# Cross-attention and expert layer on one core: where a unit's small transposes stand, and which engine makes the normalised rows

## The chip, the cores and the metric

One core of a Trainium2 chip runs the whole layer in one launch. The metric is device time in microseconds (us). Before the change three timed runs gave 1860.56, 1864.15 and 1864.39 us, median 1864.15. The profile is one more execution, with a time of its own.

## The reference, cut to what matters

```
x = x + xattn(layernorm(x), ctx)          # x (32, 112, 512), ctx (32, 375, 128), 16 heads
x = x + moe(layernorm(x))                 # 64 experts, top 8, capacity 64

xattn:  kv   = rope(ctx)                                  # (b, 375, 128)
        q_r  = per head, three weights folded into one    # (b, 16, 112, 64), then with W_kr 128 wide
        attn = softmax(q_r . k_r)                         # rows of 375
        out  = (attn @ kv) @ w_kc_kv @ Wo                 # summed over 16 heads
moe:    logits = n @ router_w.T ; top 8 of softmax ; per expert silu(x w1) * (x v1) @ w2
```

## The kernel before, in words

The program has four parts: weights are folded, queries are projected, then comes the attention of 32 batches (some 300 to 1510 us of the span), and last the placement and the experts. The change is in the attention alone.

A batch has 16 heads of 112 query rows, 1792 rows in all, and the rows of four batches are cut into 14 **units** of 512 rows (four blocks of 128). The loop body `body_steps` lists the steps of 14 units; it runs eight times over (`head`, six passes of `body`, `last`). Every engine walks this same list and does its own part of each step, so the list is the program order on all of them; semaphores order engine against engine. Two batches take 7 units, and the pattern repeats every 7.

The stages of a batch overlap: in the slot of unit t TensorE computes, in this order,

- `scores` of unit t, four blocks j = 0 to 3, three matmuls each, and between them
- `out`: the output projection of unit t-3, three to six heads spread over the four blocks, three matmuls each, summed for a batch in PSUM bank 7;
- after block 2 `ctx`, the product of probabilities and turned keys of unit t-2 (nine matmuls, bank 6);
- at the end `tr`, twelve transposes of the probabilities of unit t-1, four to each of the banks 3, 4 and 5.

VectorE takes the maximum of each scores block (`negmax`), then the reciprocal of the row sums (`rinv`), the low halves of each fp32 value that is split in two (`probTl`, `ctxTl`, `kvTl`, `kvl`), and the batch's small work. ScalarE computes the exponentials (`prob`), and the high halves (`probTh`, `ctxTh`, `kvTh`). Pool multiplies the probabilities by `rinv` (L707), rotates keys (`rope`), and splits the next unit's queries (`qpTl`, L712).

Each batch brings these steps besides, in this order over three units: `ln2a` (sum x, its statistics on VectorE, the power -0.5 on Pool into `rs2`), `ln2b` (the normalised rows `n2w`), `n2tr` (TensorE turns `n2w`, ScalarE copies the result to `n2T`), one unit later `logits` (router product, in a bank of the scores ring of three) and `route` (top 8, weights, counts, on VectorE). Keys come a unit ahead: `rope`, then `kvtr` (TensorE turns the keys) and `kvsplit`.

In the steps of one pass `ln2b` and `n2tr` stand in units 0, 3, 7 and 10, `logits` and `route` in units 1, 4, 8 and 11, `kvtr` in units 2, 6, 9 and 13, and the sum `x` with `ln2a` in units 2, 6, 9 and 13. `n2tr` and `kvtr` take their bank from the ring of 3, 4, 5 that `tr` uses. The lines that matter: `n2w` is written on Pool at L686, turned at L1152, and the keys are turned at L1160. All products of scores, `ctx` and `out` are issued at L1284, the helper `split`.

Of the kernel before, what the change touches and what calls it, by code (L numbers as in the profile page):

```python
# [10 lines left out]
ALU = mybir.AluOpType  # L11
# [65 lines left out]
def body_steps(first, last):  # L77


    s = []  # L80
    for t in range(NU + (5 if last else 0)):

        def has(n):
            return n < NU and not (first and n < 0)

        def batch_at(lag):
            found = [i for i in range(-2, GB) if last_unit(i) + lag == t and not (first and i < 0)]
            return found[0] if found else None

        def keys_at(lag):  # L90
            found = [i for i in range(1, GB + 1) if 14 * i // BLK - lag == t and not (last and i == GB)]
            return found[0] if found else None

        summed, normed, routed = batch_at(3), batch_at(4), batch_at(5)
        heads = heads_of(t - 3) if has(t - 3) else []
        if keys_at(2) is not None:
            s.append(("rope", keys_at(2)))
        if normed is not None:
            s.append(("ln2b", normed))
        for j in range(BLK):  # L100
            if t < NU:
                s += [("scores", (t, j)), ("exp", (t, j))]
            if j == 1 and (t + 1 < NU or not last):
                s.append(("qsplit", t + 1))
            if j == 2:
                if keys_at(1) is not None:
                    s += [("kvtr", keys_at(1)), ("kvsplit", keys_at(1))]
                if normed is not None:
                    s.append(("n2tr", normed))
                if routed is not None:  # L110
                    s.append(("logits", routed))
            s += [("out", (t - 3, *heads[k])) for k in range(j * len(heads) // BLK, (j + 1) * len(heads) // BLK)]
            if j == 2 and has(t - 2):
                s.append(("ctx", t - 2))
            if j == 3 and t < NU:
                s += [("rinv", t), ("norm", t)]
        if routed is not None:
            s.append(("route", routed))
        if summed is not None:
            s.append(("ln2a", summed))  # L120
        for c in range(LB):
            if has(t - 1):
                s.append(("tr", (t - 1, c)))
    return s


# [40 lines left out]
class Banks:  # L167
# [8 lines left out]
    def region(self, name, steps, times):  # L176
        count = [0] * 8
        self.turn_s = self.turn_t = 0

        def put(key, bank):  # L180
            self.at[(name, *key)] = (bank, self.total[bank] + count[bank], bank)
            count[bank] += 1

        loop = name in ("head", "body", "last")

        def s_bank():
            self.turn_s += 1
            return (self.turn_s - 1) % (NS if loop else 4)

        def t_bank():  # L190
            self.turn_t += 1
            return T0 + (self.turn_t - 1) % NT if loop else 4 + (self.turn_t - 1) % 2

        for kind, n in steps:
            if kind == "scores":
                put((kind, *n), s_bank())
            elif kind in ("fa", "fo", "logits"):
                put((kind, n, 0), s_bank())
            elif kind == "qr" or kind == "ntr" and name == "fold":
                put((kind, n, 0), ACC + n % 2)  # L200
            elif kind == "qp":
                for j in range(2):
                    put((kind, n, j), n % 2 * 2 + j)
            elif kind == "tr":
                put((kind, *n), t_bank())
            elif kind in ("kvtr", "ntr", "n2tr", "fb"):
                put((kind, n, 0), t_bank())
            elif kind == "ctx":
                put((kind, n, 0), ACC)
            elif kind == "out" and n[2] == 0:  # L210
                put((kind, n[1], 0), OUT)
            elif kind == "bank":
                put((kind, *n), n[1])
        for key, (bank, n, _) in list(self.at.items()):
            if key[0] == name:
                self.at[key] = (bank, n, count[bank])
        self.start[name] = (self.total, count)
        self.total = [a + times * c for a, c in zip(self.total, count)]
# [17 lines left out]
def attention_then_experts(nc, x, ctx, cos_t, sin_t, ident_t, steps_t, cols_t, iota_t, wquery, wkrT, woutput, routerT,  # L236
# [36 lines left out]
    with stack:  # L273
# [221 lines left out]
        def batch(g, i):  # L495
            return g * GB + i
# [158 lines left out]
        def _(pool):  # L655
# [13 lines left out]
            def step(region, g, kind, n):  # L669
                if kind == "ln1a":  # L670
                    b, u = ln1_batch(region, g, n)
                    pool.wait_ge(ln1_step, 3 * b + 3)
                    nc.gpsimd.tensor_tensor(rs1[:, u:u + 1], ve1[:, :], cols[0:S, 2:3], ALU.pow).then_inc(ln1_rstd, 1)  # L673
                elif kind == "ln2a":
                    b = batch(g, n)
                    pool.wait_ge(ln2_step, 3 * b + 3)
                    nc.gpsimd.tensor_tensor(rs2[:, n % 2:n % 2 + 1], ve2[:, :], cols[0:S, 2:3], ALU.pow
                                            ).then_inc(ln2_rstd, 1)
                elif kind == "ln2b":
                    b = batch(g, n)  # L680
                    u = n % 2
                    seen, stored = counted(pool, b + 1), counted(pool, 16 * b + 16 * u + 16)
                    pool.wait_ge(cst_in, 16 * 6)
                    pool.wait_ge(ln2_rstd, seen)
                    pool.wait_ge(rows_out[1 - u], stored)
                    nc.gpsimd.tensor_scalar(n2w[:, 0:D], x2[u][:, :], mv2[:, u, 0:1], rs2[:, u:u + 1],  # L686
                                            ALU.subtract, ALU.mult).then_inc(n2_done, 1)
                elif kind == "rope":
                    b = batch(g, n)
                    u = n % 2  # L690
                    pool.wait_ge(kv_in[u], b * 8 - u * 8 + 16)
                    if region != "fold":
                        pool.wait_ge(kv_split, b)
                    else:
                        pool.wait_ge(colb_made, 1)
                        pool.wait_ge(cst_in, 16 * 6)
                    half = DC // 2
                    src, rot = kvin[u], kvr
                    nc.gpsimd.tensor_tensor(rot[:, :, 0:half], src[:, :, half:], sin[:, :, 0:half], ALU.mult)
                    nc.gpsimd.tensor_tensor(rot[:, :, half:], src[:, :, 0:half], sin[:, :, half:], ALU.mult).then_inc(rope_step, 1)  # L700
                    pool.wait_ge(rope_step, 2 * b + 1)
                    nc.gpsimd.tensor_tensor(src[:, :, :], src[:, :, :], cos[:, :, :], ALU.mult).then_inc(rope_step, 1)
                    pool.wait_ge(rope_step, 2 * b + 2)
                    nc.gpsimd.tensor_tensor(rot[:, :, :], rot[:, :, :], src[:, :, :], ALU.add).then_inc(rope_done, 1)
                elif kind == "norm":
                    pool.wait_ge(rinv_done, g * NU + n + 1)
                    nc.gpsimd.tensor_tensor(prob[n % 2][:, :, :], prob[n % 2][:, :, :],  # L707
                                            rinv[:, n % 2, :].rearrange("s (h l) -> s h l", l=1).broadcast_to([P, BLK, L]),
                                            ALU.mult).then_inc(norm_done, 1)
                elif kind == "qsplit":  # L710
                    pool.wait_ge(q_upper, g * NU + n + 1)
                    nc.gpsimd.tensor_tensor(qpTl[n % 2][:, :], qpf[n % 2][:, :], qpTh[n % 2][:, :].bitcast(F32), ALU.subtract  # L712
                                            ).then_inc(q_split, 1)
                elif kind == "route":
                    b = batch(g, n)
                    pool.wait_ge(rt_step, RS * b + 7)
                    nc.gpsimd.tensor_copy(counts[:, bass.ds(b, 1), :], run[:, :].rearrange("s (a e) -> s a e", a=1)
                                          ).then_inc(count_done, 1)
# [172 lines left out]
        def _(dve):  # L891
            def step(region, g, kind, n):
# [56 lines left out]
                elif kind == "ln2a":  # L949
# [9 lines left out]
                    nc.vector.bn_aggr(mv2[:, u, :], st2[:, :]).then_inc(ln2_step, 1)  # L959
                    dve.wait_ge(ln2_step, 3 * b + 2)  # L960
                    nc.vector.tensor_scalar(ve2[:, :], mv2[:, u, 1:2], EPS, None, ALU.add).then_inc(ln2_step, 1)
                elif kind == "logits":
                    b = batch(g, n)
                    bank, m = plan.use(region, turn(region, g), "logits", n)
# [486 lines left out]
```

## Time and profile before

| | |
|---|---|
| median of 3 runs | 1864.15 us |
| the profiled execution: time, span | 1860.1 us, 1858.3 us |
| PE busy, instructions | 1613.5 us (87%), 8677 |
| DVE busy | 967.8 us (52%) |
| ACT busy | 758.0 us (41%) |
| POOL busy | 745.3 us (40%) |
| mean granted TensorE clock | 0.947 of full speed |

The time of an execution is 1.8 us more than its span. PE is TensorE, DVE VectorE, ACT ScalarE. In the timeline views a start is in us from the span's start, the next number is the duration, and the bracket at a row's end tells how long the engine sat idle before it and which instruction ended that. Matmuls are pipelined: the next one starts some 0.16 us before the modelled end of the one ahead.

### The profile page before, as it was taken

The numbers are of one execution on the slowest core, as the hardware profiler recorded it, in microseconds if no ns is written. First come the engines' busy times: TensorE is split into PE (matmuls) and PEld (weight loads), VectorE is DVE, ScalarE is ACT, GpSimd is POOL, SyncE is SP. The second block draws the span as 40 slices with busy tenths as digits, with TensorE's granted clock in tenths as the row PEclk, the third lists the DMA queues.
The fourth block names the chain that finished last, engine by engine and source line by source line (L and its number), as shares of the span: only waits on it lengthen the run. The fifth ranks groups of instructions, "written<-read, shape, count | busy, mean of one in ns | idle before, by whom it ended". The sixth has DMA issues, their size and how long they took to land. (4 is left out here: it accounts for less than half of the span.)

```text
span 1858.3 us, 27650 instructions
## 1 busy us (share of the span) xinstructions
PE 1613.5 (87%) x8677; PEld 1243.6 (67%) x8677; DVE 967.8 (52%) x2221; ACT 758.0 (41%) x1895; POOL 745.3 (40%) x588
## 2 busy tenths in 40 slices
PE   7999998999899989998899899988999867777776
PEld 5777777877777777777777777777777653333332
DVE  3556655556556556565556655655556543223232
ACT  2333335545545545455454545454545411111111
POOL 1000003645545455455554544545545402232232
PEclk9999999999999999999999999999999968888888
DMA  7545443114111111111111111111121037889985
GB/s 266 185 149 174 148 170 107 33 58 154 43 46 56 53 48 43 50 56 47 43 51 59 43 48 47 53 53 42 43 58 44 27 119 235 275 298 298 286 272 144
DMA packets 78703, 205.58 MB, mean 111 GB/s; under 512 B 8491, under 2 KB 34373, under 8 KB 71429
## 3 DMA queue, kind: packets, MB, share of 16 engines
q1 hardware_dynamic: 68702, 184.92, 30.5%
q0 software_dynamic: 7264, 18.09, 4.3%
q10 hardware_dynamic: 2630, 1.43, 0.3%
q8 instruction: 32, 0.52, 0.1%
q14 instruction: 75, 0.61, 0.1%
HBM read 150.52 MB, written 53.90 MB: 110 GB/s over the span
## 5 line engine op out<-in xcount | busy, mean ns | idle before, releaser
L707 POOL TENSOR_TENSOR prob<-prob,rinv 128x1500 f32<-128x1500 f32 x112 | 301.0, 2688 | 395.2 <-DVE rinv L917 395.1
L787 ACT ACTIVATE prob<-bank,negmax 128x375 f32<-128x375 f32 x448 | 256.3, 575 | 417.1 <-DVE negmax L912 417.1
L928 DVE TENSOR_TENSOR ctxTl<-bank,ctxTh 128x512 fp32r<-128x512 f32 (+1 forms) x128 | 78.2, 622 | 321.7 <-ACT ctxTh L799 321.7
L912 DVE TENSOR_REDUCE negmax<-bank 128x1 f32<-128x375 f32 x448 | 224.6, 539 | 16.4 <-PE bank L1284 9.1
L1284 PE MATMUL bank<-w_oh,ctxTh 128*112 128x512 f32 x512 | 215.9, 422 | 9.9 <-DVE x L947 9.8
L922 DVE TENSOR_TENSOR probTl<-bank,probTh 125x512 fp32r<-125x512 f32 x336 | 211.0, 684 | 17.4 <-ACT probTh L794 17.4
L712 POOL TENSOR_TENSOR qpTl<-qpf,qpTh 128x512 fp32r<-128x512 f32 x112 | 144.1, 1286 | 163.7 <-ACT qpTh L816 163.7
L1284 PE MATMUL bank<-w_ol,ctxTh 128*112 128x512 f32 x512 | 205.9, 402 | 0.0
L1284 PE MATMUL bank<-w_oh,ctxTl 128*112 128x512 f32 x512 | 205.7, 402 | 0.0
L794 ACT CAST probTh<-bank 125x512 fp32r<-125x512 f32 x336 | 173.9, 595 | 1.2 <-PE bank L1237 1.2
L1237 PEld LDWEIGHTS bank<-ident,prob 128*125 128x125 f32 x1344 | 163.7, 187 | 11.7
L1284 PE MATMUL bank<-kvTh,qpTh 128*128 128x376 f32 x448 | 160.0, 357 | 6.7 <-POOL qpTl L712 4.7
L1237 PE MATMUL bank<-ident,prob 128*125 128x128 f32 x1344 | 164.9, 272 | 0.0
L1284 PE MATMUL bank<-probTh,kvh 125*128 125x512 f32 (+1 forms) x384 | 149.4, 389 | 0.0
L1284 PE MATMUL bank<-kvTh,qpTl 128*128 128x376 f32 x448 | 149.2, 333 | 0.0
L1284 PE MATMUL bank<-kvTl,qpTh 128*128 128x376 f32 x448 | 149.0, 333 | 0.0
L1284 PE MATMUL bank<-probTl,kvh 125*128 125x512 f32 (+1 forms) x384 | 144.3, 376 | 0.0
L1284 PE MATMUL bank<-probTh,kvl 125*128 125x512 f32 (+1 forms) x384 | 140.9, 367 | 0.0
L750 POOL DMA_INDIRECT out_rows<-ysum,si x32 | 51.1, 1596 | 206.5 <-DMA out_rows<-ysum,si 188.9
L799 ACT CAST ctxTh<-bank 128x512 fp32r<-128x512 f32 (+1 forms) x128 | 67.5, 542 | 150.4 <-PE bank L1284 150.4
L1284 PEld LDWEIGHTS bank<-w_oh,ctxTl 128*112 128x112 f32 x512 | 91.3, 178 | 30.5
L673 POOL TENSOR_TENSOR rs<-ve,cols 112x1 f32<-112x1 f32 x32 | 18.5, 577 | 225.3 <-DVE ve L902 225.3
(144 smaller groups left out, 3004.1 us busy)
## 6 DMA issues: line engine op xcount, KB each, us to landing
w13s<-in_w SPq DMA_DIRECT2D x32, 1536.0 KB, 8.3
qp_rows<-qst SPq DMA_DIRECT2D x32, 896.0 KB, 4.2
qpf<-qp_rows SPq DMA_DIRECT2D x96, 256.0 KB, 2.7
w2s<-in_w SPq DMA_DIRECT2D x32, 768.0 KB, 10.6
f_q<-in_wquery SPq DMA_DIRECT2D x16, 544.0 KB, 3.9
n_rows<-n2w SPq DMA_DIRECT2D x32, 252.0 KB, 2.4
xs<-in_x SPq DMA_DIRECT2D x32, 224.0 KB, 4.3
x<-in_x SPq DMA_DIRECT2D x32, 224.0 KB, 2.6
```

The costliest lines, as they stand in the source:

```text
L673: nc.gpsimd.tensor_tensor(rs1[:, u:u + 1], ve1[:, :], cols[0:S, 2:3], ALU.pow).then_inc(ln1_rstd, 1)
L707: nc.gpsimd.tensor_tensor(prob[n % 2][:, :, :], prob[n % 2][:, :, :], rinv[:, n % 2, :].rearrange("s (h l) -> s h l", l=1).broadcast_to([P ...
L712: nc.gpsimd.tensor_tensor(qpTl[n % 2][:, :], qpf[n % 2][:, :], qpTh[n % 2][:, :].bitcast(F32), ALU.subtract).then_inc(q_split, 1)
L750: nc.gpsimd.indirect_dma_start(out, bass.IndirectOffsetOnAxis(ap=si[:, k % RING:k % RING + 1], axis=0), ysum[k % 2][:, :], None, compute_o ...
L787: nc.scalar.activation(prob[n % 2][:, j, :], banks[bank][:, 0:L], ACT.Exp, bias=negmax[:, n % 2, j:j + 1], accum_out=rsum[:, n % 2, j:j + ...
L794: nc.scalar.copy(probTh[:, j, :], banks[bank][0:LP, :]).then_inc(prob_upper, 1)
L799: last = nc.scalar.copy(ctxTh[:, c:c + w], banks[bank][:, at:at + w])
L912: nc.vector.tensor_reduce(negmax[:, n % 2, j:j + 1], banks[bank][:, 0:L], AX.X, ALU.max, negate=True).then_inc(max_done, 1)
L922: nc.vector.tensor_tensor(probTl[:, j, :], banks[bank][0:LP, :], probTh[:, j, :].bitcast(F32), ALU.subtract).then_inc(free[bank], 1)
L928: last = nc.vector.tensor_tensor(ctxTl[:, c:c + w], banks[bank][:, at:at + w], ctxTh[:, c:c + w].bitcast(F32), ALU.subtract)
L1237: last = nc.tensor.transpose(banks[bank][0:LP, j * P:(j + 1) * P], prob[n % 2][:, j, c * LP:(c + 1) * LP], ident[:, :])
L1284: mm = nc.tensor.matmul(dst, a, b, start=first and k == 0, stop=last and k == len(todo) - 1)
```

## The change

The step list and two places that follow it are changed:

1. `ln2b` moves from the head of its unit to behind the third maximum (block 2), ahead of `ctx`, and VectorE makes `n2w` instead of Pool, with the same operands.
2. `n2tr` moves from block 2 to the end of the unit, behind `tr`.
3. `kvtr` and `kvsplit` move from block 2 of a unit to the end of the unit ahead, behind `tr` (the lag is 2 instead of 1), so to units 1, 5, 8 and 12 of a pass.
4. `logits` moves from block 2 to block 1 of its unit, so in the ring of three score banks it comes ahead of scores 2 instead of behind.
5. In the loop `n2tr` and `kvtr` use bank 6 (`ACC`), the bank of `ctx`, instead of one of the ring of `tr`.

```diff
             s.append(("rope", keys_at(2)))
-        if normed is not None:
-            s.append(("ln2b", normed))
         for j in range(BLK):
             if t < NU:
                 s += [("scores", (t, j)), ("exp", (t, j))]
             if j == 1 and (t + 1 < NU or not last):
                 s.append(("qsplit", t + 1))
-            if j == 2:
-                if keys_at(1) is not None:
-                    s += [("kvtr", keys_at(1)), ("kvsplit", keys_at(1))]
-                if normed is not None:
-                    s.append(("n2tr", normed))
-                if routed is not None:
-                    s.append(("logits", routed))
             s += [("out", (t - 3, *heads[k])) for k in range(j * len(heads) // BLK, (j + 1) * len(heads) // BLK)]
+            if j == 2 and normed is not None:
+                s.append(("ln2b", normed))
+            if j == 1 and routed is not None:
+                s.append(("logits", routed))
             if j == 2 and has(t - 2):
                 s.append(("ctx", t - 2))
...
         for c in range(LB):
             if has(t - 1):
                 s.append(("tr", (t - 1, c)))
+        if normed is not None:
+            s.append(("n2tr", normed))
+        if keys_at(2) is not None:
+            s += [("kvtr", keys_at(2)), ("kvsplit", keys_at(2))]
...
                     put((kind, n, j), n % 2 * 2 + j)
             elif kind == "tr":
                 put((kind, *n), t_bank())
-            elif kind in ("kvtr", "ntr", "n2tr", "fb"):
+            elif kind in ("kvtr", "n2tr") and loop:
+                put((kind, n, 0), ACC)
+            elif kind in ("kvtr", "ntr", "fb"):
                 put((kind, n, 0), t_bank())
             elif kind == "ctx":
                 put((kind, n, 0), ACC)
...
-                elif kind == "ln2b":
-                    b = batch(g, n)
-                    u = n % 2
-                    seen, stored = counted(pool, b + 1), counted(pool, 16 * b + 16 * u + 16)
-                    pool.wait_ge(cst_in, 16 * 6)
-                    pool.wait_ge(ln2_rstd, seen)
-                    pool.wait_ge(rows_out[1 - u], stored)
-                    nc.gpsimd.tensor_scalar(n2w[:, 0:D], x2[u][:, :], mv2[:, u, 0:1], rs2[:, u:u + 1],
-                                            ALU.subtract, ALU.mult).then_inc(n2_done, 1)
...
+                elif kind == "ln2b":
+                    b = batch(g, n)
+                    u = n % 2
+                    seen, stored = counted(dve, b + 1), counted(dve, 16 * b + 16 * u + 16)
+                    dve.wait_ge(cst_in, 16 * 6)
+                    dve.wait_ge(ln2_rstd, seen)
+                    dve.wait_ge(rows_out[1 - u], stored)
+                    nc.vector.tensor_scalar(n2w[:, 0:D], x2[u][:, :], mv2[:, u, 0:1], rs2[:, u:u + 1],
+                                            ALU.subtract, ALU.mult).then_inc(n2_done, 1)
```

On TensorE, in unit 0 of a pass of the loop body, the rows run before as follows: the last scores block ahead of `ctx` (its three matmuls write bank 2), the turning of the rows `n2w` into bank 3, one `out` head (bank 7) and then `ctx`.

```order
L1284 MATMUL bank2<-kvTh0,qpTh0 128x376
L1284 MATMUL bank2<-kvTl0,qpTh0 128x376
L1284 MATMUL bank2<-kvTh0,qpTl0 128x376
L1148 REGISTER_ALU
L1150 ISA
L1152 MATMUL bank3<-ident,n2w 128x112 x4
L1284 MATMUL bank7<-w_oh,ctxTh 112x512
L1284 MATMUL bank7<-w_ol,ctxTh 112x512
L1284 MATMUL bank7<-w_oh,ctxTl 112x512
```

After the change the same engine, at the end of the same unit, has the twelve transposes of the probabilities, then the rows, and then the first scores block of unit 1.

```order
L1238 MATMUL bank3<-ident,prob1 125x128 x4
L1238 MATMUL bank4<-ident,prob1 125x128 x4
L1238 MATMUL bank5<-ident,prob1 125x128 x4
L1149 REGISTER_ALU
L1151 REGISTER_ALU
L1153 MATMUL bank6<-ident,n2w 128x112 x4
L1227 REGISTER_ALU
L1285 MATMUL bank1<-kvTh0,qpTh1 128x376
```

The four transposes of `n2w` have moved by `out`, `ctx`, a scores block, two `out` heads and `tr`, and from bank 3 to bank 6.

On VectorE, at the head of the same unit, the three maxima are now followed by the new instruction and only then by the low half of `ctx`; before, `ctxTl` stood right behind the third maximum.

```order
L904 TENSOR_REDUCE negmax<-bank0 128x1
L903 REGISTER_ALU
L904 TENSOR_REDUCE negmax<-bank1 128x1
L904 TENSOR_REDUCE negmax<-bank2 128x1
L234 ISA
L961 TENSOR_SCALAR n2w<-x20,mv2,rs2 112x512
L918 ISA
L920 TENSOR_TENSOR ctxTl<-bank6,ctxTh 128x512
```

So one instruction of 112 x 512 elements has been put between two that were neighbours.

On VectorE at the border of units 1 and 2, where `route` has just ended, before: the low halves of the probabilities, three maxima of unit 2, and then the keys.

```order
L922 TENSOR_TENSOR probTl<-bank3,probTh 125x512
L911 REGISTER_ALU
L912 TENSOR_REDUCE negmax<-bank0 128x1
L912 TENSOR_REDUCE negmax<-bank1 128x1
L912 TENSOR_REDUCE negmax<-bank2 128x1
L937 REGISTER_ALU
L938 TENSOR_TENSOR kvTl1<-bank4,kvTh1 128x375
L933 TENSOR_TENSOR kvl1<-kvr,kvh1 125x384
L926 REGISTER_ALU
L928 TENSOR_TENSOR ctxTl<-bank6,ctxTh 128x512
```

After, the keys stand ahead of the three maxima, and they read bank 6.

```order
L914 TENSOR_TENSOR probTl<-bank5,probTh 125x512
L929 REGISTER_ALU
L930 TENSOR_TENSOR kvTl1<-bank6,kvTh1 128x375
L925 TENSOR_TENSOR kvl1<-kvr,kvh1 125x384
L903 REGISTER_ALU
L904 TENSOR_REDUCE negmax<-bank0 128x1
L904 TENSOR_REDUCE negmax<-bank1 128x1
L904 TENSOR_REDUCE negmax<-bank2 128x1
L918 REGISTER_ALU
L920 TENSOR_TENSOR ctxTl<-bank6,ctxTh 128x512
```

The two key instructions have moved ahead by three maxima, and `kvTl` is now what releases the bank that `ctx` of unit 2 writes.

## Rows read from the trace of the kernel before

**Rows 1.** The page's busy time of each engine over the span

```profile
PE 1613.5 (87%) x8677; PEld 1243.6 (67%) x8677; DVE 967.8 (52%) x2221; ACT 758.0 (41%) x1895; POOL 745.3 (40%) x588
```

**Rows 2.** Waits over the span: us in total, times, longest us

```profile
PE bank L1152 <- POOL n2w L686: 93.7, 32, 4.9
...
PE bank L1276 <- ACT prob L787: 11.4, 15, 0.8
...
PE bank L1284 <- DVE x L947: 9.8, 15, 0.8
...
PE bank L1160 <- DVE probTl L922: 9.1, 17, 0.7
```

**Rows 3.** One pass of the loop in windows: us, busy per engine, clock, DMA

```profile
505.00:655.00 150.00, 134.43 (x733) 112.94 (x732) 87.55 (x188) 75.38 (x200) 79.14 (x57) 0.98 0.17 50
```

**Rows 4.** Timeline of PE around the turning of the rows, units 0 and 3

```profile
391.72 1.01 PE L1152 MATMUL bank<-ident,n2w 112*128 112x112 f32 x4 [3.10 <-POOL n2w L686]
...
581.48 0.33 PE L1284 MATMUL bank<-kvTh,qpTl 128*128 128x376 f32 x1
584.37 0.60 PE L1152 MATMUL bank<-ident,n2w 112*128 112x112 f32 x4 [2.56 <-POOL n2w L686]
...
587.58 0.33 PE L1284 MATMUL bank<-kvTh,qpTh 128*128 128x376 f32 x1
...
617.35 1.00 PE L1152 MATMUL bank<-ident,n2w 112*128 112x112 f32 x4 [3.25 <-POOL n2w L686]
...
621.97 0.34 PE L1284 MATMUL bank<-kvTh,qpTh 128*128 128x376 f32 x1
...
1443.52 1.01 PE L1152 MATMUL bank<-ident,n2w 112*128 112x112 f32 x4 [3.10 <-POOL n2w L686]
```

**Rows 5.** Windows behind a first and a second stall (clock third from the end)

```profile
584.37:587.58 3.21, 3.21 (x17) 2.67 (x18) 0.11 (x1) 1.95 (x6) 1.29 (x1) 1.00 0.00 0
617.35:620.29 2.94, 2.94 (x10) 2.40 (x11) 0.00 (x0) 0.57 (x2) 1.11 (x1) 0.50 0.16 33
```

**Rows 6.** Timeline of POOL in the unit of the second stall

```profile
615.14 2.08 POOL L686 TENSOR_SCALAR n2w<-x,mv,rs 112x512 f32<-112x512 f32 x1 [0.17 <-issue]
617.19 1.27 POOL L712 TENSOR_TENSOR qpTl<-qpf,qpTh 128x512 fp32r<-128x512 f32 x1
```

**Rows 7.** DVE tensor_scalar instructions: one group (busy, mean ns), then timelines of POOL and DVE

```profile
L906 DVE TENSOR_SCALAR xs<-xs,mv,rs 112x512 f32<-112x512 f32 x32 | 17.4, 544 | 2.4 <-POOL rs L673 0.7
...
600.47 2.69 POOL L707 TENSOR_TENSOR prob<-prob,rinv 128x1500 f32<-128x1500 f32 x1 [2.72 <-DVE rinv L917]
...
600.94 2.27 DVE L980 TENSOR_SCALAR mask<-rest 112x64 f32<-112x64 f32 x1
...
1498.66 0.20 DVE L980 TENSOR_SCALAR mask<-rest 112x64 f32<-112x64 f32 x1
```

**Rows 8.** Timeline of DVE in the unit of the second stall

```profile
614.52 1.45 DVE L912 TENSOR_REDUCE negmax<-bank 128x1 f32<-128x375 f32 x3
622.79 0.69 DVE L928 TENSOR_TENSOR ctxTl<-bank,ctxTh 128x512 fp32r<-128x512 f32 x1 [6.82 <-ACT ctxTh L799]
```

**Rows 9.** Timelines of PE, then DVE, where keys are turned behind route

```profile
603.50 0.33 PE L1284 MATMUL bank<-kvTh,qpTl 128*128 128x376 f32 x1
604.39 0.54 PE L1160 MATMUL bank<-ident,kvr 125*128 125x125 f32 x3 [0.56 <-DVE probTl L922]
...
605.47 0.40 PE L1284 MATMUL bank<-probTh,kvh 125*128 125x512 f32 x1
...
605.44 1.45 DVE L912 TENSOR_REDUCE negmax<-bank 128x1 f32<-128x375 f32 x3
608.71 0.55 DVE L938 TENSOR_TENSOR kvTl<-bank,kvTh 128x375 fp32r<-128x375 f32 x1 [1.81 <-ACT kvTh L807]
```

**Rows 10.** Timeline of PE in the tail, behind the last scores

```profile
1484.34 1.01 PE L1152 MATMUL bank<-ident,n2w 112*128 112x112 f32 x4 [3.42 <-POOL n2w L686]
...
1506.82 1.01 PE L1152 MATMUL bank<-ident,n2w 112*128 112x112 f32 x4 [4.94 <-POOL n2w L686]
```

## The prediction, as it was put on record before the result was known

> **What bounds the kernel now.** The first thing to read is the busy time of the engines: TensorE 87% of the span, VectorE 52%, Pool 40% [rows 1]. In one pass of the loop, cut out by a window of 150 us, TensorE is busy 134.4 us, VectorE 87.6, Pool 79.1 [rows 3]. So in the attention TensorE works nearly without a break, and only an edit that takes away a break of TensorE, or makes one, moves the end. The second view is therefore the waits, for rows in which PE stands on the left. One stands far ahead: the turning of the normalised rows waits for Pool's `n2w` 32 times, 93.7 us in all; the next three, for a score bank, for `x` and for the turned keys, come to 11.4, 9.8 and 9.1 us [rows 2]. The third view, the timeline of TensorE, shows what stands behind the wait. In unit 0 the third scores block's last matmul starts at 581.48 and the turning at 584.37, with 2.56 us of idle shown; in unit 3 3.25 us are shown, and 3.10 us at 391.72 and at 1443.52 [rows 4]. Between those two lie 1051.8 us; the pattern of two batches (7 units, two stalls) therefore takes 75.1 us and fills these 14 times, so 15 long stalls and, of the 32, 15 of the shorter kind; the two left over are in the tail [rows 10].
>
> The fourth view is the clock by windows. Behind the shorter stall TensorE ran at 1.00 of full speed, its 2.4 GHz; behind the longer one at 0.50, its 1.2 GHz, for the next 2.94 us [rows 5]. The same work, from the turning to the fourth scores block, took 587.58 - 584.37 = 3.21 us in the one case and 621.97 - 617.35 = 4.62 us in the other [rows 4]: a long stall costs another 1.41 us after it has ended.
>
> **What the change does, part by part.**
>
> The stall itself. Pool makes the rows only behind its multiplication of the unit before, in 2.08 us, and TensorE comes to them in the middle of the unit [rows 6]. After the change they are wanted at the end of the unit, later by an `out`, a `ctx`, a scores block, up to two `out` and twelve transposes, and are made in the middle. VectorE's price for such an instruction is 0.54 us, from the layer norm of the projection, which has the same shape and operand kinds [rows 7]. Where does it lie? In unit 3 the three maxima run from 614.52 to 615.97 and the next instruction, `ctxTl`, starts at 622.79 after 6.82 us of idle [rows 8]. Of that idle the stall and the slow clock go, 3.4 and some 1.3 us, so about 2 us are left, and 0.54 fits into them. If that cover were gone, 30 times 0.54 would be 16 us on VectorE, and even then TensorE would see it only through the maxima. VectorE now waits in that place for Pool's `rs2` and for the store of the batch before, and `ctxTl` and the fourth maximum queue behind it. Before, Pool stood 0.17 us there without a wait shown [rows 6]; the place is one that comes three maxima later. So all stalls in the loop go. 93.7 less the two of the tail (3.42 and 4.94) is 85.3 us shown for 30; the shown idle starts at the modelled end of the matmul ahead, 0.16 us later than the next could start (2.89 us from start to start in unit 0, less 0.17 for a scores matmul, against 2.56 shown), so 30 x 0.16 = 4.8 us more. The slow clock gives back 15 x 1.41 = 21.2 us. The sum is 111.3 us.
>
> The tail. At 1484.34 the stall shown is 3.42, the transposes again take 1.01 instead of 0.60 us, and the same account gives 3.42 + 0.16 + 1.4 = 5.0 us. At 1506.82 nothing else is left for TensorE to do; there only the instruction gets shorter, 2.08 to 0.54, so 1.5 us [rows 6, 7, 10].
>
> The keys. Their three transposes are moved with their evictions, not multiplied. Their wait on a bank of the `tr` ring goes, but `kvTl` now releases the bank of `ctx`. Behind `route` this shows: the scores matmul ahead of the turning starts at 603.50 and would be followed at 603.67; the turning came at 604.39, so TensorE lost 0.72 us; `ctx` started at 605.47 [rows 9]. Without that loss it would come to `ctx` at 604.75. VectorE is through with the low halves of the probabilities when the maxima start, at 605.44; now the 0.55 us of `kvTl` stand there, until 605.99 [rows 9]. So `ctx` waits 1.2 to 1.3 us where 0.72 was lost. In the other key unit of seven no `route` stands ahead; there the wait is between nothing and the same 1.3, I take 0.7, as VectorE is late there by less. The maxima come 1.1 us later than now (`kvTl` and `kvl`), and the exponentials with them, but the fourth scores block, which needs the bank of the first exponential, stands behind the nine matmuls of `ctx`.
>
> The router product. Its wait of 0.75 us per pattern (11.4 over 15 [rows 2]) was for the first exponential. The second scores-ring bank behind it is now taken by scores 2, so the same wait moves to scores 2, which stands one step later in the program now that the product is ahead of it, and the wait is shorter. Between nothing and the old 0.75, I take 0.2 us for one of the two such units and 0.25 us for the other. Bank 6 must have been left by `ctxTl` before the rows are turned: that ends at 623.48, 1.5 us behind the start of the fourth scores block at 621.97 [rows 4, 8]; the block (3 x 0.17), an `out` and twelve transposes (four take 0.60) stand between, over 2.3 us, so I take nothing. For the wait on `x`, 0.65 us now, I take 0.35, as VectorE no longer has the keys ahead of it, and for `ctx` behind a `route` without keys 0.3.
>
> Together these waits show 11.4 + 9.8 + 9.1 = 30.3 us now, 2.0 per pattern, and with 3 x 0.16 us 2.5. After: 1.3 + 0.7 + 0.2 + 0.25 + 0.35 + 0.3 = 3.1. Net 0.6 us per pattern, 15 x 0.6 = 9 us lost. The bounds: nothing of the new (gain 37) and each of the five places at the 1.3 us of the worst (6.5 per pattern, loss 60).
>
> Sum: 111.3 + 5.0 + 1.5 - 9 = 108.8 us. The profiled execution took 1860.1 us, so 1751.3; it lies 4.05 us under the median of the runs, so the same sum from the median is 1755.3. I say 1753 us.
>
> **A rule that speaks against it.** The instruction `mask`, on VectorE, takes 0.20 us at 1498.66, but 2.27 us from 600.94, and that is until 603.21, just behind the end of Pool's multiplication at 603.16 [rows 7]. It is of the same kind as the new one: a tensor_scalar from SBUF to SBUF. The Trainium skill, "SBUF — State Buffer", section "Who interferes with whom", says that VectorE in its two-port modes and GpSimd hold a pair of ports exclusively, and that whichever comes second blocks for the whole instruction of the other. By that rule, on which the trace agrees, the new instruction could stand behind a Pool instruction; what that would make of the time is the first rival.
>
> **The rivals.**
>
> *Held by Pool.* The new instruction waits for `rs2`, which Pool makes behind its multiplication, so the 2.69 us of that can't be what holds it. What can is `qpTl`, 1.27 us [rows 6, 7]: it starts after ScalarE's cast of the queries, which comes after the second exponential, about when the third maximum ends. Held for the whole of it, `n2w` takes 1.8 instead of 0.54 us. Of the 2 us of cover this still fits in unit 3, and just not where less is left. With all 1.27 on the path 30 times, 38 us of the gain go: 1791 us.
>
> *The cover was for all.* During the stalls VectorE and ScalarE caught up, and a TensorE without stalls meets them late at several places of each unit. VectorE's 87.6 of 150 us speak against it, its order speaks for it: maximum, exponential, reciprocal, low halves, next maximum is a chain through two engines. If each of 7 units loses 0.5 us more than I took, 15 x 3.5 = 52 us go: 1805 us.
>
> *The stall moves.* The change would not do what it says if the turned rows waited as long in their new place, for bank 6 or for the rows. Then only the clock and the tail would differ, 1840 to 1865 us. Against it: between the third maximum and the new place stand `ctx`, a scores block, `out` and `tr`, against 0.54 us for the rows.
>
> *Slower.* `ctx` waits for bank 6 behind `kvTl`, and `kvTl` behind `route`, whose `mask` is held by Pool. If in both key units of a pattern this grows, it eats the gain of 111.3/15 = 7.4 us where each wait is over 3.7 us more than lost there now; with 5 us each it would be 15 x 2.6 = 39 us slower, 1903 us. The 1.3 us from the rows above stand against it.
>
> **How the numbers follow.** My forecast, 1735 to 1770 us, has 0.70: it holds while the waits that I put at 3.1 us per pattern are from 1.9 to 4.2 (15 x 1.2 = 18 us less, 15 x 1.1 = 17 us more). Held by Pool 0.08, cover for all 0.13, stall moves 0.04, slower 0.05. The likeliest case gives 1753. Eight in ten lie from 1737 to 1797, which takes in the first rival and most of the second. No change is what lies within 0.2%, 3.7 us, about what a measurement of this kernel can tell. Faster holds the first three cases and a part of the fourth, 0.92; same 0.03; slower 0.05.
>
> **What would show it.** In the waits of after, the row of the turned rows for their maker is gone or under 5 us. The transposes of `n2w` take 0.6 us everywhere, and the clock in the loop is 1.00. The pattern takes 67 to 69 us, not 75.1. `n2w` on VectorE has a mean of 0.54 us; near 1.8 is the first rival. `ctx` has a new wait for `kvTl` of 1.2 to 1.3 us, once per pattern, and a shorter one. The prediction is wrong if waits of TensorE for exponentials or `probTl` sum to over 50 us, or if the pattern stays above 72.

## The result, and the profile after

The changed kernel took 1740.52 us (median of 4 runs, 1737.91 to 1742.28); the kernel before, beside it on the same chip, 1864.27 us (4 runs, 1860.56 to 1868.82). The ratio is 0.9348, 95% interval 0.9323 to 0.9373: faster by 123.7 us, or by 117.8 us between the two profiled executions (1860.1 and 1742.3). The forecast was 1753 us; 1735 to 1770 was its own range.

The page of after, its busy times, against [rows 1]:

```profile
PE 1585.3 (91%) x8677; PEld 1233.2 (71%) x8677; DVE 987.4 (57%) x2253; ACT 757.5 (44%) x1895; POOL 679.3 (39%) x556
```

TensorE is busy 28 us less with the same number of instructions; Pool has given 32 instructions and 66 us away; VectorE is busy 20 us more, 17.2 of them in these instructions (the group below). The waits of TensorE in after (us in total, times, longest us):

```profile
PE bank L1285 <- DVE kvTl L930: 26.6, 29, 1.3
...
PE bank L1285 <- ACT prob L779: 4.0, 9, 1.0
PE bank L1153 <- DVE n2w L961: 3.3, 1, 3.3
...
PE bank L1285 <- DVE x L939: 1.5, 4, 0.7
```

The 93.7 us for `n2w` of [rows 2] have become 3.3, in one place. New is a wait of `ctx` for the low halves of the turned keys, `kvTl`, 26.6 us in all. The group of the instruction that makes the rows (busy us, mean ns of one, then idle before):

```profile
L961 DVE TENSOR_SCALAR n2w<-x,mv,rs 112x512 f32<-112x512 f32 x32 | 17.2, 538 | 1.1 <-POOL rs L678 0.7 <-issue 0.4
```

Now the unit that answers to the second stall of [rows 4] and to [rows 6 and 8]. TensorE, after:

```profile
595.99 1.47 PE L1238 MATMUL bank<-ident,prob 128*125 128x128 f32 x12
597.30 0.55 PE L1153 MATMUL bank<-ident,n2w 112*128 112x112 f32 x4
597.62 0.42 PE L1285 MATMUL bank<-kvTh,qpTh 128*128 128x376 f32 x1
```

VectorE, after:

```profile
592.11 1.45 DVE L904 TENSOR_REDUCE negmax<-bank 128x1 f32<-128x375 f32 x3
593.48 0.54 DVE L961 TENSOR_SCALAR n2w<-x,mv,rs 112x512 f32<-112x512 f32 x1
...
595.59 0.69 DVE L920 TENSOR_TENSOR ctxTl<-bank,ctxTh 128x512 fp32r<-128x512 f32 x1 [1.58 <-ACT ctxTh L791]
```

Pool, after:

```profile
594.49 1.30 POOL L704 TENSOR_TENSOR qpTl<-qpf,qpTh 128x512 fp32r<-128x512 f32 x1 [1.93 <-ACT qpTh L808]
```

The rows are ready at 594.02 and are turned at 597.30, right behind the transposes of the probabilities and with no wait. VectorE still has 1.58 us to spare behind them. Pool's `qpTl` begins only at 594.49, when `n2w` is done.

Three patterns (7 units each) of either kernel, cut by windows of one pattern's length (busy us and count of PE, PEld, DVE, ACT, POOL, then clock, DMA share, GB/s). Before:

```profile
505.00:580.10 75.10, 67.38 (x368) 56.58 (x367) 44.03 (x95) 37.77 (x100) 39.66 (x29) 0.98 0.17 50
...
sum 225.30, PE 201.91 PEld 169.60 DVE 131.66 ACT 113.22 POOL 118.98; mean PE 67.30 PEld 56.53 DVE 43.89 ACT 37.74 POOL 39.66
```

After:

```profile
583.00:650.68 67.68, 65.32 (x366) 55.96 (x366) 45.29 (x98) 37.83 (x100) 35.54 (x26) 1.00 0.18 54
...
sum 203.04, PE 196.26 PEld 167.92 DVE 135.11 ACT 113.31 POOL 106.62; mean PE 65.42 PEld 55.97 DVE 45.04 ACT 37.77 POOL 35.54
```

A pattern went from 75.10 to 67.68 us, 7.42 less. TensorE's idle time in it fell from 75.10 - 67.30 = 7.80 to 67.68 - 65.42 = 2.26 us, its busy time by 1.88 us with the clock at 1.00 instead of 0.98. Fifteen patterns give 15 x 7.42 = 111.3 us; 6.5 of the 117.8 lie elsewhere.

### The profile page after: what moved, and what is told of

Its sections match the earlier page's. It is cut to its first block, busy times and chain, and to the rows that moved or that the text cites. A ratio compares the mean times of both kernels' runs of the same rounds, so it can differ in the third digit from the quotient of the medians.

```text
span 1740.4 us, 27411 instructions
## 1 busy us (share of the span) xinstructions
PE 1585.3 (91%) x8677; PEld 1233.2 (71%) x8677; DVE 987.4 (57%) x2253; ACT 757.5 (44%) x1895; POOL 679.3 (39%) x556
## 4 chain that ended last, share of the span: by engine, by line
PE 47%; DMA 16%; DVE 15%; issue 11%; ACT 9%; POOL 1%; DVEq 0%; ACTq 0%; POOLq 0%; SPq 0%
PE bank L1285 36%; DMA out_rows<-ysum,si 13%; ACT prob L779 5%; DVE probTl L914 5%; DVE negmax L904 3%; PE bank L1238 3%; ACT ctxTh L791 2%; DMA f_q<-in_wquery 2%; DVE ctxTl L920 2%; PE bank L1153 1%; DMA xg<-n_rows,gi 1%; PE bank L1384 1%; PE bank L1277 1%; DVE mask L981 1%; ACT qpTh L808 1%
## 5 line engine op out<-in xcount | busy, mean ns | idle before, releaser
L1285 PE MATMUL bank<-w_oh,ctxTh 128*112 128x512 f32 x512 | 203.2, 397 | 2.9 <-DVE x L939 1.5
L1285 PE MATMUL bank<-w_ol,ctxTh 128*112 128x512 f32 x512 | 202.1, 395 | 0.0
L1285 PE MATMUL bank<-w_oh,ctxTl 128*112 128x512 f32 x512 | 202.0, 395 | 0.0
L1285 PE MATMUL bank<-probTh,kvh 125*128 125x512 f32 (+1 forms) x384 | 148.8, 387 | 26.6 <-DVE kvTl L930 26.6
L1285 PEld LDWEIGHTS bank<-probTh,kvh 125*128 125x128 f32 x384 | 72.5, 189 | 62.8 <-issue 33.9
```

Of the source, the lines that this page charges most:

```text
L1285: mm = nc.tensor.matmul(dst, a, b, start=first and k == 0, stop=last and k == len(todo) - 1)
```

## The experiments

The change has five parts: the engine that makes the rows, the place where they are made and turned, the place of the keys, the place of the router product, and the bank of the turned rows and keys. The theory on trial was the prediction's: the distance from the making to the turning gives all, the other moves cost a little. Each run below was timed against the kernel before on the same chip (median 1860.74 us for the first three and the sixth, 1863.07 us for the others). A pattern's time is the mean of ten patterns in the middle of the loop.

**The place alone: Pool makes the rows as before.** Against the changed kernel, the branch of `ln2b` goes back from VectorE's block to Pool's, and the step to the head of its unit; the turning stays at the end:

```diff
+        if normed is not None:
+            s.append(("ln2b", normed))
         for j in range(BLK):
...
-            if j == 2 and normed is not None:
-                s.append(("ln2b", normed))
```

> All of the change, except that Pool still makes the normalised rows, at the head of their unit; they are turned at the unit's end. My theory: the gain comes from the place of the turning, since Pool is through with the rows 2 to 5 us before TensorE comes to their new place. Expected 1735 to 1750 us, with no wait of TensorE for Pool's rows in the loop, and the tail 1.5 us longer. Rival: VectorE's quarter of Pool's price is what counts, or Pool's 2.08 us in the way of the queries' split is felt; then 1765 us or more.

Measured: 1738.36 us, ratio 0.9340 (0.9317 to 0.9363), the same as the changed kernel; a pattern takes 67.63 us. Pool's timeline, and then TensorE's:

```profile
592.65 2.08 POOL L687 TENSOR_SCALAR n2w<-x,mv,rs 112x512 f32<-112x512 f32 x1 [0.17 <-issue]
```

```profile
597.21 0.55 PE L1153 MATMUL bank<-ident,n2w 112*128 112x112 f32 x4
```

Pool's slow instruction is through at 594.73, 2.5 us before the turning. The exchange of engines is worth nothing in the loop. (This run also keeps the moves of the keys and of the router product; two runs below put them at 0.40 us lost and 0.42 us gained per pattern, so together at nothing.) The exchange is worth something only where no work lies between: at the end of the tail the wait is 4.9 us here and 3.3 in the changed kernel.

**The engine alone.** Against the kernel before, VectorE makes the rows where Pool made them in the list, and all steps stay:

```diff
-                    nc.gpsimd.tensor_scalar(n2w[:, 0:D], x2[u][:, :], mv2[:, u, 0:1], rs2[:, u:u + 1],
-                                            ALU.subtract, ALU.mult).then_inc(n2_done, 1)
...
+                    nc.vector.tensor_scalar(n2w[:, 0:D], x2[u][:, :], mv2[:, u, 0:1], rs2[:, u:u + 1],
+                                            ALU.subtract, ALU.mult).then_inc(n2_done, 1)
```

> The kernel before, with VectorE instead of Pool making the normalised rows, at the old place at the head of the unit; nothing else moves. My theory: the rows are ready 1.5 us sooner, so the two stalls of a pattern of 7 units fall from 2.7 and 3.4 to about 1.1 and 1.7 us, the slow clock behind the longer one goes (1.4 us), and VectorE's maxima start up to 1 us later without harm: 15 x 4.7 = 70 us and some in the tail, 1785 to 1800 us. Rival, that the engine makes most of the gain: 1760 us or less. Rival, that VectorE's wait for Pool at the head of the unit holds up its maxima: 1820 us or more.

Measured: 1795.9 us, ratio 0.9655 (0.9636 to 0.9673), a pattern 71.47 us. Its wait, and two of the stalls on TensorE:

```profile
PE bank L1152 <- DVE n2w L960: 47.6, 32, 3.3
```

```profile
638.81 0.60 PE L1152 MATMUL bank<-ident,n2w 112*128 112x112 f32 x4 [0.94 <-DVE n2w L960]
...
670.17 0.60 PE L1152 MATMUL bank<-ident,n2w 112*128 112x112 f32 x4 [1.61 <-DVE n2w L960]
```

Half of the stall goes and half stays: 3.63 of the 7.42 us per pattern. The transposes behind these two take 0.60 us, at full clock. But in the middle of the loop every second pattern has a first stall of 1.94 to 2.17 us instead of 0.94, and behind three of these five the clock fell (0.72 of full speed over the next 6 us, from 852.73, 996.38 and 1140.29). So the slow clock went for the most part, not wholly. Engine and place overlap: 3.6 us per pattern for the engine alone, 7.5 for the place, 7.4 for both.

**The keys back in block 2.** Against the changed kernel:

```diff
+            if j == 2 and keys_at(1) is not None:
+                s += [("kvtr", keys_at(1)), ("kvsplit", keys_at(1))]
...
-        if keys_at(2) is not None:
-            s += [("kvtr", keys_at(2)), ("kvsplit", keys_at(2))]
...
-            elif kind in ("kvtr", "n2tr") and loop:
+            elif kind == "n2tr" and loop:
```

> All of the change but the move of the keys: they are turned in block 2 of their unit again, in a bank of the ring of the probabilities' transposes. My theory: the move of the keys costs, as the product of probabilities and keys now waits 1.25 and 0.6 us per pattern for bank 6, where 0.56 were shown before; undoing it gives 0.8 to 1.2 us per pattern, 12 to 18 us, so 1722 to 1730 us. Rival, that the keys in block 2 hold up the eviction of that product: the same as the changed kernel or up to 15 us slower, 1740 to 1755 us.

Measured: 1735.26 us, ratio 0.9326 (0.9304 to 0.9349); the interval lies over that of the changed kernel, and a pattern takes 67.28, 0.40 us less. The waits:

```profile
PE bank L1285 <- DVE x L939: 9.9, 15, 0.8
PE bank L1161 <- DVE probTl L914: 9.6, 17, 0.7
PE bank L1285 <- ACT prob L779: 9.3, 22, 1.4
```

The 26.6 us for `kvTl` are gone, and the old waits of [rows 2] for `probTl` and `x` are back at their old size; scores also wait longer for exponentials, 9.3 us instead of 4.0. The expectation of a clear gain failed: VectorE is late behind `route` in both orders, and the move of the keys only chose which step of TensorE meets that.

**The router product back in block 2.** Against the changed kernel:

```diff
+            if j == 2 and routed is not None:
+                s.append(("logits", routed))
...
-            if j == 1 and routed is not None:
-                s.append(("logits", routed))
```

> All of the change but the move of the router product: it stands behind the third scores block again. My theory: TensorE then meets the first exponential with the router product instead of with scores 2, one step sooner in its program, and the 0.75 us shown before in one unit of a pattern come back in place of 0 to 0.5: 0.4 to 0.9 us per pattern, 6 to 14 us, so 1745 to 1754 us. Rival, that the ring of three banks makes both orders alike: 1738 to 1743 us.

Measured: 1747.48 us, ratio 0.9385 (0.9345 to 0.9426), a pattern 68.10. Two waits of it:

```profile
PE bank L1285 <- DVE kvTl L930: 26.5, 29, 1.3
...
PE bank L1277 <- ACT prob L779: 9.3, 20, 0.8
```

The product waits again for the first exponential, as in [rows 2], and 0.42 us per pattern are lost. The intervals of the two kernels overlap, but pattern and wait go together: 15 x 0.42 puts this move of the change at a gain of some 6 us.

**The turned rows take their bank from the ring.** Only the bank of `n2tr` is as before, the place stays:

```diff
-            elif kind in ("kvtr", "n2tr") and loop:
+            elif kind == "kvtr" and loop:
                 put((kind, n, 0), ACC)
-            elif kind in ("kvtr", "ntr", "fb"):
+            elif kind in ("kvtr", "ntr", "n2tr", "fb"):
                 put((kind, n, 0), t_bank())
```

> All of the change but one bank: the normalised rows are turned at the unit's end into a bank of the ring of the probabilities' transposes, not into bank 6. My theory: TensorE then waits, right behind the transposes, until VectorE has taken the first low half out of that bank, 1.0 to 2.0 us twice per pattern, so 2 to 4 us per pattern of 7.4 are lost again: 1770 to 1800 us. Rival, that the place in the program alone counts and the bank does not: 1738 to 1745 us.

Measured: 1772.23 us, ratio 0.9537 (0.9496 to 0.9579), a pattern 69.86. The wait that came, and one case of it:

```profile
PE bank L1153 <- DVE probTl L914: 34.0, 31, 1.7
```

```profile
604.54 0.60 PE L1153 MATMUL bank<-ident,n2w 112*128 112x112 f32 x4 [1.23 <-DVE probTl L914]
```

So it could have gone as in the rival "The stall moves": the turned rows stand behind twelve transposes, and in the ring of three banks they wait for VectorE's low halves of the transposes just ahead. Bank 6 is free there, and that gives some 32 of the 124 us (15 x 2.18, from 69.86 and 67.68 us per pattern).

**What holds VectorE behind `route`.** The wait for `kvTl` remained. In the changed kernel VectorE does, at that place:

```profile
578.43 2.26 DVE L981 TENSOR_SCALAR mask<-rest 112x64 f32<-112x64 f32 x1
...
581.14 1.88 DVE L914 TENSOR_TENSOR probTl<-bank,probTh 125x512 fp32r<-125x512 f32 x3
...
582.93 0.54 DVE L930 TENSOR_TENSOR kvTl<-bank,kvTh 128x375 fp32r<-128x375 f32 x1
```

while Pool has:

```profile
577.96 2.69 POOL L699 TENSOR_TENSOR prob<-prob,rinv 128x1500 f32<-128x1500 f32 x1 [2.42 <-DVE rinv L909]
```

`mask` begins 0.47 us behind the start of Pool's multiplication and ends 0.04 us behind its end. For an experiment `route` was moved from its place ahead of the sum `x` and the transposes to the end of its unit, behind the low halves and the keys:

```diff
-        if routed is not None:
-            s.append(("route", routed))
...
+        if routed is not None:
+            s.append(("route", routed))
```

> The changed kernel, and the step that routes a batch is moved behind the transposes and the keys of its unit, so that VectorE takes the low halves of the probabilities and of the keys first. My theory: its mask instruction is held 2.07 us by Pool's multiplication, and all of VectorE's queue with it; behind the transposes the multiplication has ended, mask takes 0.2 us, and the 1.25 us wait of TensorE for the keys' low half goes, with some of 0.3 to 0.5 us elsewhere: 15 to 28 us faster than the changed kernel, 1712 to 1726 us. Rival, that TensorE is bound by its own work and these waits turn into others: 1735 to 1742 us.

Measured: 1693.22 us, ratio 0.9093 (0.9067 to 0.9118), a pattern 64.65. VectorE, at the place of the rows above:

```profile
572.35 1.89 DVE L914 TENSOR_TENSOR probTl<-bank,probTh 125x512 fp32r<-125x512 f32 x3 [0.30 <-ACT probTh L786]
...
574.15 0.54 DVE L930 TENSOR_TENSOR kvTl<-bank,kvTh 128x375 fp32r<-128x375 f32 x1
...
575.79 0.20 DVE L981 TENSOR_SCALAR mask<-rest 112x64 f32<-112x64 f32 x1
```

Two patterns in windows, as above:

```profile
570.00:634.65 64.65, 64.49 (x369) 56.19 (x368) 41.38 (x97) 37.99 (x100) 35.59 (x26) 1.00 0.20 58
634.65:699.30 64.65, 64.01 (x366) 55.68 (x365) 40.57 (x96) 37.80 (x100) 35.52 (x26) 1.00 0.19 56
```

`mask` takes 0.20 us, and TensorE is idle 0.40 us of 64.65 in the mean of the two. The gain was more than expected, 3.03 us per pattern. Most of it are the waits for `kvTl`, 1.27 and 0.59 us, with 0.16 for each. A part was not to be seen among the waits of TensorE's products. The first and fourth product and the step behind the last of a `ctx` in the unit behind a `route` without keys, in the changed kernel:

```profile
611.33 0.39 PE L1285 MATMUL bank<-probTh,kvh 125*128 125x256 f32 x1
...
611.93 0.39 PE L1285 MATMUL bank<-probTh,kvh 125*128 125x256 f32 x1
...
614.05 0.33 PE L1285 MATMUL bank<-kvTh,qpTh 128*128 128x376 f32 x1
```

and with `route` moved:

```profile
603.95 0.28 PE L1285 MATMUL bank<-probTh,kvh 125*128 125x256 f32 x1
...
604.31 0.28 PE L1285 MATMUL bank<-probTh,kvh 125*128 125x256 f32 x1
...
606.09 0.33 PE L1285 MATMUL bank<-kvTh,qpTh 128*128 128x376 f32 x1
```

Three products take 0.60 us in the one and 0.36 in the other; the whole `ctx` takes 2.72 against 2.14 us. The 0.58 us are in no idle time of TensorE; only the weight loads of the changed kernel have a row that fits, which is gone where `route` is moved:

```profile
PEld bank L1285 <- DVE probTl L914: 9.3, 39, 0.5
```

With 1.27 + 0.59 + 2 x 0.16 that makes 2.76 of 3.03 us. The rest, some 0.3 us, is in three small stretches that the starts of TensorE's instructions show: the transposes of a unit with the turning of keys behind them take 1.69 us in the changed kernel (from 615.24) and 1.56 with `route` moved (from 607.28); behind the longer wait for `kvTl` the second product of `ctx` starts 0.34 us after the first, against 0.24; and in every second pattern the `ctx` behind a `route` without keys starts 0.16 us later (at 678.77).

The edit moves the whole step, and not `mask` alone. In the changed kernel `route` keeps VectorE from 577.79 to 581.14, 3.35 us, of which some 2.07 are the hold of `mask` and the rest the other instructions of the step. The hold is longer than the longest wait that went, 1.27 us, so it would be enough for that one; how the 47 us divide between the hold and the rest of the step isn't shown.

**The same move alone, on the kernel before.** The edit is the same two lines.

> The kernel before, with the routing step alone moved behind the transposes of the probabilities. My theory: VectorE's 2.07 us behind Pool go here too, but TensorE's two stalls for the normalised rows hang on Pool's chain and stay; what goes is 0.72 and 0.17 us for the keys and some 0.6 us inside the product of probabilities and keys, 1.3 to 1.5 us per pattern: 1838 to 1846 us. Rival, that the move is worth the same 47 us with or without the stalls: 1812 to 1820 us.

Measured: 1822.42 us, ratio 0.9774 (0.9724 to 0.9823), a pattern 72.70, so 2.40 less. The waits:

```profile
PE bank L1152 <- POOL n2w L686: 84.0, 32, 4.9
...
PE bank L1276 <- ACT prob L787: 11.3, 15, 0.8
```

The waits of [rows 2] for `probTl` (9.1 us) and `x` (9.8) are gone, and the stall for `n2w` is 9.7 us shorter. These three come to 28.6 us, 1.9 per pattern, and the expectation, 1838 to 1846 us, had only the first of them. The two moves add up, and a little more: 2.40 and 7.42 us alone, 75.10 - 64.65 = 10.45 together.

**Keys back and `route` last.** Both edits on the changed kernel.

> The changed kernel with the routing step behind the transposes, and the keys turned in block 2 of their unit again, in the ring. My theory: with VectorE no longer held, neither place of the keys makes TensorE wait, and it takes 1688 to 1700 us, as with the keys at the unit's end. Rival, that the keys' move is needed for the gain: 1705 us or more.

Measured: 1686.94 us, ratio 0.9071 (0.9029 to 0.9112), a pattern 64.39: the fastest version run, though its interval lies over that of the one with `route` moved alone. Two waits of it:

```profile
PE bank L1285 <- ACT prob L779: 3.7, 8, 0.8
PE bank L1153 <- DVE n2w L961: 3.3, 1, 3.3
```

Once VectorE isn't late, TensorE waits for keys in neither place, and where they stand matters little (0.26 us per pattern).

## Why the prediction was right, and where it missed

*What bounds the kernel.* Right: only breaks of TensorE counted. VectorE got 1.1 us more work in each pattern and the time fell.

*The stall and the slow clock.* The prediction put 85.3 + 4.8 + 21.2 = 111.3 us, 7.42 per pattern. The stalls of the loop are gone, and the clock is 1.00 in all three patterns of the windows. That the pattern lost just 7.42 us is a balance and in part luck: stalls and busy time gave 5.81 + 1.88 = 7.69, and other waits took 0.27 back. The busy time of TensorE fell by 1.88 us per pattern, against the 1.41 of the slow clock and 2 x 0.16 of modelled overlap.

*VectorE's price.* Put at 0.54 us from an instruction of the same shape, measured 538 ns (533 to 546 in all 32). Put at 2 us was the cover in unit 3; `n2w` and the 1.58 us of idle behind it are 2.1.

*The mis-sized term: the waits that take the place of the old ones.* Put at 3.1 us per pattern against 2.5 before, a loss of 15 x 0.6 = 9 us. All idle time of TensorE in a pattern is now 2.26 us; before, without the two stalls of 2.56 and 3.25, it was 7.80 - 5.81 = 1.99. So the loss is 0.27 us per pattern, 4 us, and what the stall gave over its estimate (5.81 against 85.3/15 = 5.69 shown, and 0.15 us more of busy time than the 1.73 above) takes even that back. The places, after, on TensorE:

```profile
583.60 0.50 PE L1285 MATMUL bank<-probTh,kvh 125*128 125x512 f32 x1 [1.27 <-DVE kvTl L930]
...
620.71 0.49 PE L1285 MATMUL bank<-probTh,kvh 125*128 125x512 f32 x1 [0.59 <-DVE kvTl L930]
...
707.02 0.45 PE L1285 MATMUL bank<-kvTh,qpTh 128*128 128x376 f32 x1 [0.45 <-ACT prob L779]
```

The two waits for `kvTl`, worked out as 1.2 to 1.3 and taken as 0.7 us, came as 1.27 and 0.59. What was taken too large are the rest, for which no row stood: scores 2 at 0.2 + 0.25 us shows 0.45 in every second pattern, so half; `x` at 0.35 shows almost nothing on TensorE (1.5 us in the whole run). And the 0.3 us for `ctx` behind a `route` without keys should not have been in the sum at all: that delay is real, 0.58 us, but it was there before too, hidden between the products of `ctx` (2.73 us in the kernel before, against 2.72 after), so it changed nothing. The first product of that `ctx` and the step behind it, before:

```profile
638.85 0.39 PE L1284 MATMUL bank<-probTh,kvh 125*128 125x256 f32 x1
...
641.58 0.33 PE L1284 MATMUL bank<-kvTh,qpTh 128*128 128x376 f32 x1
```

*The tail.* Put at 5.0 + 1.5 = 6.5 us. Of the two waits of [rows 10] the first is gone. What that gave can be read from the starts of TensorE's transposes of the probabilities: in the last unit but one the changed kernel is 109.5 us ahead (1366.92 against 1476.45), in the last 115.0 (1375.34 against 1490.32), so 5.5 us. The last wait shows 3.32 instead of 4.94, 1.6 shorter where 1.5 was put, and its transposes still take 1.01 us, not the 0.6 that was foretold for all:

```profile
1390.58 1.01 PE L1153 MATMUL bank<-ident,n2w 112*128 112x112 f32 x4 [3.32 <-DVE n2w L961]
```

*The sum.* From the profiled execution 108.8 us were forecast and 117.8 came, 9 us more: the new waits cost 4 us instead of 9, and stalls and busy time gave 4 more than was put. That nothing else is left over is luck. By the same transposes the changed kernel is 3.8 us late just before the first stall (352.97 against 349.19), then gains 113.3 us over fifteen patterns, 2.0 more than 15 x 7.42, and gains another 1.7 from the start of the last turning to the end of the span (349.8 against 351.5 us); the prediction had no term for any of these. For the 2.0 us of the loop one source shows: in the kernel before, the first of the shorter stalls (2.43 us, at 357.12) also had the slow clock behind it, 0.72 of full speed over 6 us, which makes sixteen such stretches where the prediction counted fifteen. That 1753 lies 12.5 us over the measured median is this and the spread of single executions, 1.8 us over the median in the profiled one of after and 1.7 where the forecast was set between 1751.3 and 1755.3.

*The rivals.* "Held by Pool": `n2w` has a mean of 538 ns, and `qpTl` starts behind it; refuted, though none of the 32 falls under an instruction of Pool, so whether it would be held there isn't shown. "The cover was for all": waits for exponentials sum to 4.0 us; refuted. "The stall moves": no wait for the rows in the loop; refuted here, though with a bank of the ring 34 us of wait came for the 93.7 that went. "Slower": the worst wait of `ctx` is 1.27 us, far from 3.7; refuted. But its mechanism, `mask` held under Pool's multiplication, was at work all the time: the place of `route` cost 41 us in the kernel before (1863.1 to 1822.4) and 47 in the changed one (1740.5 to 1693.2), and the prediction used it only as a threat, to the new instruction and to a longer wait for `kvTl`, and not as a price that the kernel already paid.

## What to carry to other kernels

A wait between two engines goes away when enough other work stands between maker and user; a faster engine for the maker then adds nothing, and without the distance it gave half. Give the moved step a buffer that is free at its new place, or it queues in the ring of the step that now stands ahead of it. And when the largest wait is gone, look for instructions, on the engine that the next wait names, which take many times their price elsewhere: `mask` at 2.27 against 0.20 us stood in the trace before, and moving its whole step was worth another 47 us.

## What the runs showed of the hardware that was not expected

A VectorE instruction can be held by Pool and look busy. In the changed kernel `mask`, by line (min, median and max ns):

```profile
L981 DVE TENSOR_SCALAR mask<-rest x32: 195/2265/2267, 374.8 to 1395.3; 112x64 f32<-112x64 f32 x32
```

and with `route` moved:

```profile
L981 DVE TENSOR_SCALAR mask<-rest x32: 194/195/197, 381.1 to 1353.6; 112x64 f32<-112x64 f32 x32
```

It is the same instruction. In the changed kernel the 30 long ones all begin 0.47 to 0.48 us into Pool's multiplication and end with it, and the two of 0.20 us have none beside them; with `route` moved it begins at the earliest 0.02 to 0.03 us ahead of the multiplication's end. `kvl`, which reads two SBUF tiles, shows the same once in the changed kernel: 2.15 us at 314.53, 0.95 us into a multiplication, against 0.55 us outside. Not every instruction is held: `ve`, of 112x1, takes 0.15 us in the middle of one. The Trainium skill, "SBUF — State Buffer", section "Who interferes with whom", has VectorE's two-port modes and GpSimd holding a pair of ports from each other for whole instructions; the end of `mask` 0.04 us behind Pool's end agrees.

The clock did not fall behind every stall of one length. With `route` moved in the kernel before, two stalls of TensorE of nearly the same length:

```profile
574.74 1.00 PE L1152 MATMUL bank<-ident,n2w 112*128 112x112 f32 x4 [2.54 <-POOL n2w L686]
...
607.61 0.60 PE L1152 MATMUL bank<-ident,n2w 112*128 112x112 f32 x4 [2.53 <-POOL n2w L686]
```

Behind the first the transposes ran at once at the lower level (1.00 us for four), behind the second at the higher; windows give 0.50 from 574.74 to 576.80 and 0.74 from 607.61 to 610.20, so there it fell later and for a part. In all, windows of 6 us show the slow clock behind 19 of the 30 stalls of that loop, which last 1.86 to 2.60 us. In the kernel before it fell behind one of the 15 shorter stalls (1.84 to 2.56 us) and behind all 15 longer ones (3.10 to 3.25 us). What decided between stalls of one length stays open.
